# Gate spreads of the experts layer: two tiles side by side in the two halves of the partitions

**Profiler page.** The page is one execution under the profiler, slowest core; times in us unless marked ns, Lnnn a source line. Parts: engine busy times, 40 slices in busy tenths (PEclk is TensorE's granted clock), DMA queues, the critical chain, the costliest instruction groups (busy, mean ns, idle before and its releaser), DMA issues. The chain is left out here.

```text
span 1464.0 us, 40313 instructions
## 1 busy us (share of the span) xinstructions
PE 1352.1 (92%) x14362; PEld 1165.3 (80%) x14362; DVE 1070.1 (73%) x2357; ACT 981.4 (67%) x3470; POOL 476.7 (33%) x534
## 2 busy tenths in 40 slices
PE   7599999999489999999998999999999999985878
PEld 5488888887389999999997788888888888874755
DVE  2488888887477777777774577777777777765975
ACT  2299999999247554445445577777777777773964
POOL 4055555444312121212120123222232322234945
PEclk9799999999699999999999899999999999998965
DMA  9111111000200000000000000000000000000012
GB/s 235 42 40 38 37 37 35 31 16 14 78 9 16 7 14 8 14 7 14 7 7 1 1 2 1 0 0 0 0 0 0 0 0 0 0 2 1 0 33 70
DMA packets 17853, 29.93 MB, mean 20 GB/s; under 512 B 3816, under 2 KB 8648, under 8 KB 17672
## 3 DMA queue, kind: packets, MB, share of 16 engines
q1 hardware_dynamic: 16264, 26.72, 6.2%
q0 software_dynamic: 1536, 2.53, 0.6%
HBM read 24.27 MB, written 3.74 MB: 19 GB/s over the span
## 5 line engine op out<-in xcount | busy, mean ns | idle before, releaser
L1216 ACT ACTIVATE f_silu<-f_psD 128x228 f32<-128x228 f32 x256 | 92.3, 361 | 176.1 <-PE f_psD L277 174.8
L720 ACT ACTIVATE a_E<-a_E,a_rmax 114x114 f32<-114x114 f32 x512 | 191.9, 382 | 22.9 <-DVE a_rmax L836 22.9
L1346 DVE TENSOR_TENSOR f_hid<-f_silu,f_psW 128x228 f32<-128x228 f32 x256 | 99.5, 389 | 85.1 <-ACT f_silu L1216 68.1
L793 POOL TENSOR_TENSOR a_E<-a_E,a_rinv 114x912 f32<-114x912 f32 x64 | 111.3, 1739 | 145.0 <-DVE a_rinv L857 145.0
L877 DVE TENSOR_TENSOR a_qkT_low<-a_psM,a_qkT_high 128x456 f16<-128x456 f32 (+1 forms) x192 | 119.4, 622 | 40.7 <-ACT a_qkT_high L683 28.5
L793 POOL TENSOR_TENSOR f_x<-f_x,a_rinv 114x912 f32<-114x912 f32 x64 | 108.8, 1710 | 118.4 <-DVE a_rinv L857 118.4
L275 PE MATMUL a_psM<-a_xT_high,a_late_high 128*128 128x228 f16 x512 | 136.5, 267 | 10.4 <-DVE a_qkT_low L877 8.4
L683 ACT ACTIVATE a_qkT_high<-a_psM 128x456 f16<-128x456 f32 (+1 forms) x160 | 87.3, 546 | 87.1 <-PE a_psM L277 80.9
L718 ACT ACTIVATE f_x<-f_x 114x114 f32<-114x114 f32 x512 | 144.0, 289 | 0.0
L275 PE MATMUL f_psU<-f_late_high,f_hid_high 128*114 128x256 bf16 x512 | 142.2, 278 | 1.0 <-DVE H L1366 0.2
L277 PE MATMUL f_psU<-f_late_high,f_hid_low 128*114 128x256 bf16 x512 | 139.8, 273 | 0.0
(11 more groups left out here) (256 smaller groups left out, 4308.9 us busy)
## 6 DMA issues: line engine op xcount, KB each, us to landing
a_next_piece<-f_late_dram SPq DMA_DIRECT2D x16, 256.0 KB, 2.7
a_after_piece<-a_late_dram SPq DMA_DIRECT2D x16, 256.0 KB, 2.9
f_next_piece<-a_late_dram SPq DMA_DIRECT2D x16, 256.0 KB, 2.7
out_dram<-H SPq DMA_DIRECT2D x32, 114.0 KB
f_x<-patches_dram SPq DMA_DIRECT2D x9, 384.0 KB, 11.1
H<-tok_rows SPq DMA_DIRECT2D x36, 32.0 KB, 4.2
raw_a_qk<-a_qk_dram SPq DMA_DIRECT2D x1, 1024.0 KB, 14.7
tok_W<-tok_W_dram SPq DMA_DIRECT2D x1, 768.0 KB, 4.5
```

What stands on the lines that cost most here:

```text
L720: m = act.activation(x, x, ACT.Exp, bias=rmax[d][0:S, n:n + 1], accum_out=total)
L793: pool.tensor_tensor(E[d][0:S], E[d][0:S], rinv[d][0:S, :].unsqueeze(2).to_broadcast([S, 8, S]), ALU.mult).then_inc(scaled, 1)
L1216: act.activation(act_s[j % 2][:].rearrange("p s k -> p (s k)"), psD[j % 2][:, 0:PAIR], ACT.Silu).then_inc(silu_done, 1)
L1346: dve.tensor_tensor(hid[j % 2][:].rearrange("p s k -> p (s k)"), act_s[k][:].rearrange("p s k -> p (s k)"), psW[k][:, 0:PAIR], ALU.mult).t ...
```

**Timings so far.**

| | before |
|---|---|
| time of the profiled execution | 1465.73 us |
| its span on the core | 1464.0 us |
| TensorE matmuls busy | 1352.1 us (92%), 14362 |
| VectorE busy | 1070.1 us (73%), 2357 |
| ScalarE busy | 981.4 us (67%), 3470 |
| GpSimd busy | 476.7 us (33%), 534 |
| between 620 and 780 us of the span: TensorE, VectorE, ScalarE busy | 158.69, 121.94, 80.05 of 160 us |

**Task.**

```python
def _L0_ffn_ref(x, hasher_w, keys, values_down, values_up, scale):
    h = jnp.einsum('btd,pd->btp', x, hasher_w)
    sim = jnp.einsum('btp,np->btn', h, keys)
    vals, idx = jax.lax.top_k(sim, TOP_K)
    w = jax.nn.softmax(vals, axis=-1)
    out = jnp.zeros_like(x)
    for k in range(TOP_K):
        ik = idx[..., k]
        proj = jax.nn.silu(jnp.einsum('btd,btdp->btp', x, values_down[ik]))
        o = jnp.einsum('btp,btpd->btd', proj, values_up[ik])
        out = out + o * w[..., k:k + 1]
    return x + out * scale
```

**Patch.**

`wparts` is laid out as (half of the partitions, high or low, 32 experts), so that after its transposition partitions 0 to 63 of `wT` hold both halves of the gates of 32 experts and 64 to 127 those of the other 32. The columns of `iota` and the rows of `sel` are ordered to match: the experts of even tiles lie in the first half, those of odd tiles in the second. At odd tiles two spreads are issued, each with 64 rows, one for the tile before and one for this tile; at even tiles there is none.

```diff
-    wparts = sb(name + "wparts", [P, 2, 2, EXPERTS], BF16)
+    wparts = sb(name + "wparts", [P, 2, 2, 2, EXPERTS // 2], BF16)
...
                 m.then_inc(down_done, 1)
-                if not (p.first and j < 2):
-                    pe.wait_ge(hid_done, p.val(NT, j - 1))
-                pe.matmul(psW[k][:, 0:PAIR], sel[:, j, :], wT[p.p0 % 2][:].rearrange("p s k -> p (s k)"),
-                          start=True, stop=True).then_inc(spread_done, 1)
+                if j % 2 == 1:
+                    if not (p.first and j == 1):
+                        pe.wait_ge(hid_done, p.val(NT, j - 1))
+                    for g in range(2):
+                        part = slice(g * P // 2, (g + 1) * P // 2)
+                        pe.matmul(psW[g][:, 0:PAIR], sel[part, j - 1 + g, :], wT[p.p0 % 2][part].rearrange("p s k -> p (s k)"),
+                                  start=True, stop=True).then_inc(spread_done, 1)
...
-                dve.tensor_copy(wparts[0:S, :, 0, :], wrow[0:S]).then_inc(w_step, 1)
+                dve.tensor_copy(wparts[0:S, :, :, 0, :], wrow[0:S].rearrange("p s (g e) -> p s g e", g=2)).then_inc(w_step, 1)
...
-                    dve.tensor_tensor(wparts[0:S, s, 1, :], wrow[0:S, s, :], wparts[0:S, s, 0, :],
-                                      ALU.subtract).then_inc(wparts_done, 1)
+                    dve.tensor_tensor(wparts[0:S, s, :, 1, :], wrow[0:S, s, :].rearrange("p (g e) -> p g e", g=2),
+                                      wparts[0:S, s, :, 0, :], ALU.subtract).then_inc(wparts_done, 1)
...
-            for half in range(2):
-                part = slice(half * EXPERTS, (half + 1) * EXPERTS)
-                act.activation(c["sel"][part].rearrange("p j (q r) -> p (j q) r", r=EDIM),
-                               c["identb"][part, part].unsqueeze(2).to_broadcast([EXPERTS, EXPERTS, EDIM]), ACT.Copy)
+            per = P // EDIM
+            for block in range(P // EDIM):
+                part, g = slice(block * EDIM, (block + 1) * EDIM), block // 2
+                act.activation(c["sel"][part].rearrange("p (j g) (q r) -> p g j q r", g=2, r=EDIM)[:, g],
+                               c["identb"][part, part].rearrange("p (j q) -> p j q", q=per).unsqueeze(3).to_broadcast(
+                                   [EDIM, EDIM // per, per, EDIM]), ACT.Copy)
...
-            act.activation(c["iota"][:], psI[:, :], ACT.Copy)
+            act.activation(c["iota"][:].rearrange("p (g j q) -> p g j q", g=2, q=per),
+                           psI[:, :].rearrange("p (j g q) -> p g j q", g=2, q=per), ACT.Copy)
```

More of the change, by code:

```diff
@@ L1129, in shared @@
                         m = pe.transpose(out[:, s * S:(s + 1) * S],
-                                         wparts[0:S, s].rearrange("p a e -> p (a e)"), identb[0:S, 0:S])
+                                         wparts[0:S, s].rearrange("p g a e -> p (g a e)"), identb[0:S, 0:S])
                 m.then_inc(filled[k], 1)
```

**Effect.** Slower: a run takes 2.2% more time than it did.

The changed kernel takes 1495.03 us (median of 2 runs, 1495.01 to 1495.06) against 1463.26 us: 31.8 us more, a ratio of 1.0221 with a 95% interval of 1.0196 to 1.0245. It is slower, as forecast, but by 31.8 us where 12 were forecast, and the time lies above the range of 1453 to 1489 us. Whether it is slower by more than 2% the interval leaves open.

What follows compares the result with a forecast made beforehand. The prediction took TensorE to bound the experts stage, with VectorE a good three quarters busy. Its terms were 1463.3 - 12.7 (saving) + 25.5 (stalls) = 1476 us; it predicted 1475 us, range 1453 to 1489 us.

Steps and rivals of the forecast that it cites:

- right sign: Whole kernel: predicted slower, 1475 us against 1463.3 us; chances 0.91 within 2%, 0.08 slower and 0.01 faster by over 2%.
- TensorE would stand for the residual and for the gates: Experts stage: late multiplies stop TensorE 1.05 us at the residual, 0.65 us at the gates; 25.5 us over 15 pairs.
- the rows of the next pair slip: Experts stage, VectorE: the next pair's rows also come late, moving the residual's end from 653.6 to about 653.75.
- the saving: Experts stage, TensorE: two side-by-side spreads of 228 columns cost about 0.10 us together, saving 128 x 0.1 = 12.7 us.
- the price: Second attention: two 64-row matmuls in different halves start 0.05 us apart, 114 columns for the price of half.
- the moved constants: Embedding: moved constants are of the same size as before and cost nothing.
- The rival that the forecast held against itself: Experts stage: VectorE catches up while TensorE stands; 1458 us with 0.5 us a pair, 1451 us with none; no separate chance.

**Why the forecast of 1475 us had the right sign and the wrong size.**

Tiles are counted from 0 to 15 in each pair of sequences; a couple is an even tile and the odd one behind it. The spread is the small matmul that lays out a tile's gates for VectorE's multiply, and the rows are the next pair's normalised tokens. The stage is the time from the first to the last `down` matmul of the experts layer.

- **The main cause of the 31.8 us is that the even tiles' gate spreads come a tile late.** With this alone, two full 128-row spreads at each odd tile and none at even ones, the kernel took 1485.3 us, 21.6 us more than the kernel before (1463.7 us beside it). VectorE stands at its multiply until the spread has come (idle before it 85.1 us, 68.1 of them for SiLU, before; 113.6 us, 99.6 of them for the spread, after), and what follows on VectorE comes late in two places: the rows of the next pair and the residual, for which TensorE waits in tile 3 (1.96 us before, 3.05 after), and the gates, for which it waits in tile 15 (1.94 before, 2.55 after).
- **This step of the forecast held, a little too large.** It said that TensorE would stand for the residual and for the gates, and put that at 1.05 and 0.65 us a pair, 25.5 us in all; measured were 21.6 us, and in the waits of the changed kernel 13.0 us more for rows and residual together and 7.1 us more for the gates. It also said that the rows of the next pair slip, which was right: with the residual put ahead of the multiply in the changed kernel its wait fell from 7.7 to 2.5 us, but the kernel came down only from 1495.0 to 1490.6 us, since the rows' lateness stays.
- **The step that failed is the saving: two half spreads side by side were to save 0.1 us for each of 128 couples, "128 x 0.1 = 12.7 us" (the product is 12.8).** In place of the saving there was a cost of 8 to 10 us: the changed kernel is 9.7 us slower than the one with full rows and the same lateness (1495.0 against 1485.3 us), and its stage is 7.9 us longer (421.7 against 413.8 us). The 0.10 us of sharing are real: with both spreads in one half of the partitions, so that they can't share (the odd tiles then get the even tiles' gates, with the same amount of work), an odd tile without a stall took 1.68 us and not 1.58. What the forecast put at nothing is the way there and back. When TensorE goes from 128-row matmuls to 64-row ones, the new weights are not loaded during the matmul before, and neither are they on the way back: 0.24 us there and back, against 0.10 us saved. A couple without a stall takes 2.82 us and not 2.68. With one half-row spread at each tile, in time and alone, the kernel took 1508.3 us, 44.6 us more than before, with none of the new waits: twice as many passages and nothing shared. That the half spread itself is not slow, only the change of rows, is seen in the run of half-row matmuls of the second attention, where from the second couple on each load starts 0.05 us ahead of its matmul (906.52 and 906.57 us).
- The Trainium skill says in "TensorEngine Tiling (Array Packing)", section "Key Properties", that a change of tiling mode drains TensorE, while one of tile doesn't. The traces here agree: 0.24 us for the way from full to half rows and back, and no such gap within the run of half rows in the second attention, where couples of 114 columns follow each other at 0.05 us from the second on.
- **How the evidence misled.** The forecast took the price from 64-row matmuls of the second attention that follow each other at 0.05 us. Each of those rows is a couple (x2), so that two matmuls of 114 columns take 0.05 us together, and the reading that halves share was right. But the rows are the second and third couple of a run of twelve. Both ends of the run stand right beside them in the trace of before:

```profile
905.95 0.38 PE L276 MATMUL a_psM<-a_late_low,a_xT_high 128*114 128x512 f16 x1
906.16 0.38 PE L277 MATMUL a_psM<-a_late_high,a_xT_low 128*114 128x512 f16 x1
906.47 0.13 PEld L521 LDWEIGHTS a_psS<-a_qkT_high 64*114 64x114 f16 x2 [0.39 <-issue]
...
907.09 0.22 PE L521 MATMUL a_psS<-a_qkT_high,a_qkT_low 64*114 64x114 f16 x2
907.24 0.42 PE L275 MATMUL a_psM<-a_late_high,a_xT_high 128*114 128x512 f16 x1
```

  Full matmuls of 512 columns follow each other at 0.21 us here; the first 64-row one comes 0.31 us after the last, and its weight load with it. On the way back the full matmul comes 0.15 us behind the last couple, which otherwise takes 0.05. That is 0.10 us too much at either end, paid there once for twelve couples, and in the experts once for one.
- **The sum with the right terms.** 1463.3 + 21.6 + 9.7 = 1494.6 us. The forecast's own terms add up to 1476 us. Its saving of 12.7 us turned into a cost of 9.7, 22.4 us worse, and its stalls were 3.9 us too many; together that is 18.5 of the 19 us missed. The two errors have opposite signs, so the smaller one hid a part of the larger by luck. The forecast that the moved constants cost nothing is not contradicted by anything: the experts' first `down` starts at 399.6 us before and 398.6 us after.
- The rival that the forecast held against itself, that one stall pays for the other, did not come about: both stalls stand in every pair, and when the one for the residual was made 5.2 us shorter, the one for the gates stayed as it was (16.3 and 16.2 us). What the waits do absorb is extra matmul time: with both spreads in one half, 12.8 us more of it made the stage only 6.2 us longer.

**What to carry to other kernels.**

Packing two small matmuls into the array pays when they stand in a run of their kind: count the passages between full and partial rows, price one from the entry to a run and not from its middle, and compare it with what sharing saves (here 0.24 us against 0.10 us, so one couple is too short a run; by these two numbers three couples would just pay, an estimate). Where an operand that another engine multiplies with is produced in couples, the first of the two is late by a whole step, and an engine that works in order hands that lateness to everything behind it; look for the places where the profile before shows something arriving just in time, as they stop at once. Here the matmul starts 0.05 us behind the end of the residual in nearly every pair. Where the trace of a later kernel records a wait for the residual, the distance is 0.06 us, so that such a small and constant distance is a wait already, though the list of waits before has only 0.2 us for it.

**What the runs showed of the hardware.**

- The passage from full to half rows and back costs the same 0.24 us whether one half-row matmul or two side by side stand between the full ones: 0.19 us and not 0.10 before it, 0.19 to 0.20 us behind it, and 0.15 us and not 0.11 to the next. Next to matmuls that have another shape anyway (to 32 columns for the hash, with 32 rows for sim) it adds 0.10 to 0.11 us, as full-row spreads pay a gap there too: 0.18 to 0.19 us from the spread to them, and 0.19 us from the hash to `up`. Next to the transposes the gaps of the half spread are as wide as elsewhere (0.19 and 0.20 us); tiles 3 and 15 are no longer for it because TensorE already stood there before (for 0.12 to 0.24 us at tile 3).
- In the records such a passage isn't idle time of the matmul row, as the modelled ends of 0.26 us cover it. It shows in the weight load: its start falls together with that of its matmul, and PEld has a gap of 0.19 us put down to "issue" (23.9 us over 127 couples after, none before).
